# Storing the first half of the output as whole 512 KB token tiles instead of 256 KB column halves

### Which function is being tuned?

```
h = embed(x)                                  # (4, 512, 1024) float32
h = h + attention(layernorm(h))
gate = silu(layernorm(h) @ Wg.T)              # 3584 hidden features
h = h + (gate * (layernorm(h) @ Wu.T)) @ Wd.T # returned: 2048 tokens x 1024, 8.39 MB
```

### Which lines change?

For tiles 0 to 7 SyncE now waits until the second column half of a tile is added (steps 8 to 15) and stores the whole tile, 128 rows of 4 KB, in one transfer. For tiles 8 to 15 the stores stay as they were, 128 rows of 2 KB each. There are 24 stores in place of 32, and the last wait counts these. `KD` is 8 and `NT` is 16. Nothing changes on the other engines.

```diff
-            for x in range(2 * NT):
+            for x in range(KD, 2 * KD):
+                t = tail_tile(x)[0]
+                sp.wait_ge(dve_out, dve_tiles(x + 1))
+                sp.wait_ge(pool_out, x + 1 - dve_tiles(x + 1))
+                sp.dma_start(out[t * P:(t + 1) * P, :], htile(t)).then_inc(out_done, 16)
+            for x in range(2 * KD, 2 * NT):
                 t, j = tail_tile(x)
                 if dve_tile(x):
                     sp.wait_ge(dve_out, dve_tiles(x) + 1)
...
-            sp.wait_ge(out_done, 32 * NT)
+            sp.wait_ge(out_done, 16 * (2 * NT - KD))
```

### What does the profiler show before the change?

The page is one execution under the profiler, slowest core; times in us unless marked ns, Lnnn a source line. Parts: engine busy times, 40 slices in busy tenths (PEclk is TensorE's granted clock), DMA queues, the critical chain, the costliest instruction groups (busy, mean ns, idle before and its releaser), DMA issues.

```text
span 1431.4 us, 20835 instructions
## 1 busy us (share of the span) xinstructions
PE 1388.5 (97%) x6671; PEld 633.3 (44%) x6671; DVE 977.5 (68%) x1462; ACT 1078.8 (75%) x1174; POOL 380.0 (27%) x487
## 2 busy tenths in 40 slices
PE   6799998999999999999999999999999999999997
PEld 4333254344444444444444444444444444444445
DVE  6788575466766667677667666676776676666768
ACT  2488756878777877877787778778777877787783
POOL 5311143212221222122222212221221222122217
PEclk7699999999999999999999999999999999999999
DMA  5580034001101110111011011101100110111336
GB/s 137 106 135 1 1 133 163 30 29 45 45 29 44 44 43 16 44 44 44 29 44 44 15 44 44 44 29 44 44 30 29 44 44 29 44 44 43 120 118 235
DMA packets 35827, 82.03 MB, mean 57 GB/s; under 512 B 6018, under 2 KB 16579, under 8 KB 35792
## 3 DMA queue, kind: packets, MB, share of 16 engines
q1 hardware_dynamic: 34800, 81.06, 18.1%
q10 hardware_dynamic: 480, 0.39, 0.2%
q0 software_dynamic: 512, 0.13, 0.1%
HBM read 61.37 MB, written 19.92 MB: 57 GB/s over the span
## 4 chain that ended last, share of the span: by engine, by line
PE 92%; DVE 3%; ACT 2%; issue 1%; POOL 1%; DMA 1%; ACTq 0%; DVEq 0%; POOLq 0%
PE banks L1352 27%; PE banks L1339 27%; PE banks L1353 27%; PE banks L1231 2%; PE banks L1196 2%; PE banks L1282 2%; PE banks L1183 2%; PE banks L1295 1%; ACT banks L687 1%; DVE nmax L961 1%; PE banks L1216 1%; PE banks L1320 1%; PE banks L1251 1%; PE banks L1280 1%; DVE hres L1029 1%
## 5 line engine op out<-in xcount | busy, mean ns | idle before, releaser
L1029 DVE SCALAR_TENSOR_TENSOR hres<-banks,cur,hres 128x512 f32<-128x512 f32 x864 | 630.1, 749 | 315.8 <-PE banks L1339 315.1
L1352 PE MATMUL banks<-xT,wreg 128*128 128x512 f16 x1792 | 680.3, 380 | 3.8 <-ACT banks L687 2.0
L1353 PE MATMUL banks<-xT,wreg 128*128 128x512 f16 x1792 | 679.9, 379 | 0.0
L684 ACT ACTIVATE banks<-banks,cur 128x1024 f32<-128x1024 f32 x392 | 426.4, 1088 | 158.7 <-PE banks L1353 158.7
L1339 PE MATMUL banks<-zT,wreg 128*128 128x512 f16 x1792 | 532.8, 379 | 0.0
L687 ACT ACTIVATE banks<-banks,cur 128x1024 f32<-128x1024 f32 x392 | 426.6, 1088 | 80.5 <-PE banks L1353 79.3
L1352 PEld LDWEIGHTS banks<-xT,wreg 128*128 128x128 f16 x1792 | 175.2, 98 | 228.8 <-DVE sums L1045 10.0
L1339 PEld LDWEIGHTS banks<-zT,wreg 128*128 128x128 f16 x1792 | 175.3, 98 | 206.3
L1353 PEld LDWEIGHTS banks<-xT,wreg 128*128 128x128 f16 x1792 | 175.5, 98 | 205.1 <-issue 0.8
L530 POOL CAST zT<-sums 128x512 f16<-128x512 f32 x112 | 68.7, 614 | 719.9 <-DVE sums L1045 719.9
L532 POOL TENSOR_TENSOR zT<-sums,zT 128x512 f16<-128x512 f32 x112 | 129.8, 1159 | 9.0
(11 more groups left out here) (156 smaller groups left out, 606.5 us busy)
## 6 DMA issues: line engine op xcount, KB each, us to landing
qst<-gu_q SPq DMA_DIRECT2D x56, 512.0 KB, 3.2
qst<-dn_q SPq DMA_DIRECT2D x28, 512.0 KB, 4.5
hkeep<-hres SPq DMA_DIRECT2D x16, 512.0 KB, 2.6
xT<-qkd SPq DMA_DIRECT2D x36, 128.0 KB, 5.5
xT<-hkeep SPq DMA_DIRECT2D x8, 512.0 KB, 7.0
out<-xT SPq DMA_DIRECT2D x16, 256.0 KB, 3.0
qkd<-hres SPq DMA_DIRECT2D x8, 384.0 KB, 3.4
wreg<-hkeep SPq DMA_DIRECT2D x5, 512.0 KB, 7.7
```

What stands on the lines that cost most here:

```text
L684: act.activation(bank(0, 2), bank(0, 2), ACT.Copy, scale=cur[:, a, k:k + 1])\
L1029: dve.scalar_tensor_tensor(out=av, in0=ps, scalar=sc, in1=av, op0=ALU.mult, op1=ALU.add)\
L1352: pe.matmul(bank(2 * m + h), w, xT[:, 2 * p + h, k, 0, :], start=(k == 0), stop=False, skip_group_check=k > 0)
L1353: pe.matmul(bank(2 * m + h), w, xT[:, 2 * p + h, k, 1, :], start=False, stop=True, skip_group_check=k > 0)\
```

### How long did it take before?

| | |
|---|---|
| median of 3 runs | 1437.27 us (1433.8 to 1438.1) |
| the profiled execution | 1433.25 us |
| its span in the profile | 1431.4 us |
| TensorE (PE) busy | 1388.5 us, 97% |
| VectorE (DVE) busy | 977.5 us, 68% |
| stores of the output | 32 of 256 KB, 2.1 to 3.0 us from issue to landing (median by source) |

### Did it help?

Change in run time: +0.27%.

The changed kernel takes 1440.07 us (median of 20 runs, 1436.18 to 1441.81) against 1436.72 us before (20 runs, 1432.45 to 1438.10): 3.35 us more by the medians. The ratio of the means is 1.0027, 95% interval 1.0019 to 1.0035, so 3.9 us slower (2.7 to 5.0). That is within 0.3% (the interval reaches 0.35%), and inside the range forecast around 1439.8 us.

What follows compares the result with a forecast made beforehand. The prediction took the stores to bound the kernel's end: 15.3 us for 6.0 MB after 1418 us plus a 0.7 us tail ends at 1434 against 1431.4 us, 2.6 us more, so 1439.8 us, range 1436.0 to 1442.5.

Steps and rivals of the forecast that it cites:

- What is unsent when the second half of the tokens begins sets the end: At the kernel's end, stores are the limit: bytes unsent at about 1418 us set the end; VectorE has little work left.
- 6.0 MB remain then, at 385 and 405 to 423 GB/s, which ends the data at 1433.3 us: After 1418 us: 4.2 MB in 2 KB rows take 10.9 us, 1.8 MB in 4 KB rows 4.4 us, together 15.3 us.
- A tail of 0.7 us for the last writes: After the data end at 1433.3 us, the last writes take 0.7 us, ending the span at 1434 us.
- The sum: Span end: data to 1433.3 us plus a 0.7 us tail gives 1434 against 1431.4 us, 2.6 us more.
- Whole rows drain so much faster that the backlog is gone: Counter-case at the end: backlog gone before VectorE's last adds at 1426.5 us; end 1.9 us earlier, total 1435.4 us.

### Why was the prediction right, and which term it lacked?

**The main cause.** The change is slower by 3.9 us (2.7 to 5.0), mainly because 2.1 MB of stores that had gone out in free DMA time before the first second half was ready now go out after it, through queues that are full until the end. In the profiles the last stretch, from the first matmul that transposes the result back to the end, grew from 31.9 to 35.3 us: 2.4 of these 3.4 us are the late bytes, and the last 1.0 us is one DMA engine that finishes after the others. Three numbers show the first part: with the early stores left out and nothing in their place, the last stretch stayed at 31.9 us, so they had been free; with the same waits as the change but two 256 KB halves per tile it was 35.8 us, against 35.3 with whole tiles, so it is the lateness and not the size of a transfer; and with half of the bytes held back the full traffic ended 1.0 us later than before, with all of them 2.4 us later.

**"What is unsent when the second half of the tokens begins sets the end": right.** VectorE's last add ended at the same distance from the first transposing matmul in both kernels (27.02 us), while the full traffic behind it ended 2.4 us later.

**"6.0 MB remain then, at 385 and 405 to 423 GB/s, which ends the data at 1433.3 us": right in its sum.** Laid on the clock of the kernel before, the full traffic of the changed kernel ended at 1433.0 us; 2.6 MB had gone out by 1418 us on that clock (7.26 us at 358 GB/s), where 2.4 were forecast. The rates were 382 GB/s for halves and about 400 for whole tiles. The Trainium skill, "DMA: Bandwidth & Descriptors", section "Where 436 GB/s comes from", says that transfers between HBM and SBUF are bound by the HBM side at about 358 GB/s, which it works out as one core's part of a stack that two cores share. Here one core ran alone, and its stores moved at 382 to 400 GB/s for 20 us; the measurement decides.

**A tail of 0.7 us for the last writes: this is the step that failed.** The sum gave 2.6 us, and the last stretch grew by 3.4. The full traffic (all sixteen DMA engines writing) ended 0.3 us earlier than the sum had it, and what came behind it took 1.8 us (1437.2 - 1435.4) in place of 0.7. In the first 1.1 us of this one DMA engine wrote alone, at 22 GB/s. A 16 KB packet of instructions, which took some 0.9 us of one engine, fell among the full queues, and the engine that carried it had no free time to catch up; before the change the queues ran empty right after the same packet, and no engine was late at the end. With TensorE's code moved by 120 instructions, so that the packet came ahead of the first store, the lone engine was gone and the time from first store to end fell from 24.1 to 23.1 us, while the full traffic still took 22.3. That is one execution, in which TensorE also ran its first 3.6 us at a granted clock of 0.54; but the profiles agree: one engine is late where the queues stay full behind the packet, less so where they ran nearly dry once, and none is where the packet comes before the stores or the queues run empty behind it. The packet moved with TensorE's code, so it is TensorE's; which DMA engine carries it, the trace does not tell. The Trainium skill, "Runtime: NRT & Kernel Launch", section "Instruction fetch mechanics", has instructions refilled in blocks of 16 KiB over a DMA queue, at a cost that is "mostly hidden". The size agrees with the packets here. The page means the cost to the engine that fetches; here it fell on the stores beside the fetch, hidden before the change and about 1 us after it.

**The total.** 1439.8 us was forecast and 1440.07 measured. Part of that closeness is luck: of the missing 0.8 us, 0.55 was made up by the kernel before, whose median was 1437.27 us over the three runs at hand and 1436.72 over twenty.

**"Whole rows drain so much faster that the backlog is gone": did not happen.** 4 KB rows moved 5% faster than 2 KB rows (400 against 382 GB/s), worth 0.5 us on 4.2 MB; the 2.1 MB held back take 5.3 us at 400.

What stays open: the 3.4 us of the profiled stretch and the 3.9 us of the ratio differ by less than the interval, but each stretch was profiled once, so whether one engine is late by the same 1.1 us in every execution is not shown.

### What carries over to other kernels?

Where the stores set the end, ask when each byte can first leave, not how large the transfers are: bytes that fill a hole in the DMA's time are free, and the same bytes held back for a larger transfer are paid at the queue's rate less the holes that remain. A full queue also has no room for anything else: here a packet of instructions, hidden until then, showed up at the end as one late engine. To judge a change at the end of a long kernel, measure from a landmark shortly before it, since runs differ by more in the part that did not change.

### What did the runs show that was not expected?

Two kernels with 120 more instructions on TensorE began the transposing at a mean granted clock of 0.52 and 0.54 for 3.6 us, mostly the 1.2 GHz level. In one of them TensorE had been busy 6.55 of the 8.93 us before it, at 0.99 (stretch, us, busy time of five engines, granted clock, DMA share, GB/s):

```profile
1410.00:1418.93 8.93, 6.55 (x32) 2.79 (x30) 6.75 (x11) 4.78 (x6) 1.85 (x3) 0.99 0.00 0
```

In the changed kernel without the shift TensorE had been busy for the same 6.55 of 8.93 us, and the stretch behind it, 1401.87 to 1405.4 us, ran at the full 2.4 GHz level:

```profile
1392.94:1401.87 8.93, 6.55 (x32) 2.77 (x30) 6.76 (x11) 4.78 (x6) 1.85 (x3) 1.00 0.00 0
1401.87:1405.40 3.53, 3.53 (x25) 2.71 (x26) 2.71 (x5) 1.08 (x2) 2.61 (x3) 1.00 0.02 5
```

Why the clock fell in these two alone was not tried.
